# A linear-attention layer with a mixture of experts: the experts end with the first batch, and the first heads' rounded operands are made in the experts' stage

## The chip, the cores and the metric

The kernel runs on one core of a Trainium2 chip. The metric is the device time of one execution in microseconds (us). A core has five engines with queues of their own: PE (TensorE, matrix products; PEld is its weight load), DVE (VectorE), ACT (ScalarE), POOL (GpSimd) and SP (SyncE, which issues the transfers here). They wait for each other through semaphores only. TensorE's granted clock is one of two levels, 1.2 or 2.4 GHz; a mean of 0.58 over a stretch is the share of the upper one.

## What is computed

The input is x[4, 512, 256]: four batches of 512 tokens. Everything is float32.

```python
xn = layernorm(x)
# s: gated delta rule, 16 heads of 128
q, k, v = silu(conv4(xn @ W_qkv))            # causal convolution of four taps per channel
q, k = l2norm(q) / sqrt(128), l2norm(k)
beta = sigmoid(xn @ W_b);  g = -exp(A_log) * softplus(xn @ W_a + dt_bias)
for t: S = S * exp(g[t]); delta = (v[t] - k[t] @ S) * beta[t]; S += outer(k[t], delta); o[t] = q[t] @ S
s = rmsnorm(o * silu(xn @ W_z)) * norm_weight @ W_out
# g: eight experts of 176 units, two per token, and a shared one of 352
g = silu(sum_e comb[e] * (silu(xn @ w_gate[e]) * (xn @ w_up[e])) @ w_down[e] + shared(xn))
out = x + s * g
```

## The kernel before, in words

There are two blocks of instruction streams, with all engines meeting between them: `front` and `mixer`.

`front` normalises the tokens, turns them (`xnT`, also stored to memory), makes the decays and the experts' weights per token, and then runs `Moe`, the experts' stage. A float32 product is made of three products of rounded halves: an operand's upper half is a rounding copy on ScalarE (`XH`, `WH`, `HH`), the lower half a subtraction on GpSimd (`XL`, `WL`, `HL`), and TensorE does lower x upper, upper x lower and upper x upper. `Moe` goes over four batches (`tb`) and in each over 14 tiles of 128 hidden units (`i`): 56 tiles, each with two projections of six matmuls (L238), a SILU on ScalarE (L169), products and a scan of one head's decays on VectorE (L186 to L199), `HL` on GpSimd (L228) and the down projection (L252). The rounded tokens have two buffers, used in turn by the batches. `store` writes a batch's gate.

`mixer` treats 64 pairs of batch and head, called heads here, in a software pipeline written out by hand: `for t in range(LAST)` on every engine, with the order of the work inside a step set by the order of the calls. In step t head a1 = t-1 is projected (`project`, L771: key, query, value, six matmuls each) and convolved (`tap0` on ScalarE, L1039; three taps on VectorE, L1222); head a2 = t-2 is turned (`turn_k`, `turn_q`, `turn_v`, L777), its Gram matrices made (`grams`, L798) and masked (`masked`, L1240). `turn_v` comes last in a step, since its bank is free only after the fourth `masked`. From step 16 (`DEPTH`) on, head hc = t-16 runs its four chunks of the state: `solve` (L887), `outputs` (L898, L902), `state` on VectorE (L1260 for the first chunk, L1264 after), `state_in` (L874), `residual` on VectorE (L1250). Steps 1 to 15 without a state are called the fill here, the steps after 64 the drain.

The triangular systems of eight heads at a time (a group) are inverted on VectorE: 31 columns, two operations each (L1308, L1310), then a copy of the inverse (L1317). `COLUMNS` cuts the columns into pieces; `eliminate(c)` does one piece, four places to a step, and a group takes up four of every eight steps. The first place of a step is ahead of `state` of chunk 0.

SyncE issues all transfers in order: in a step the decays of head t-1 (`decays`, L645, L646), the spill of head t-3 (L659, which waits for GpSimd's scaled V), the projection weights of head t+1 (L638, L639), and later the masked blocks.

Of the kernel before, what the change touches and what calls it, by code (L numbers as in the profile page):

```python
# [4 lines left out]
FP32 = mybir.dt.float32  # L5
# [48 lines left out]
class Moe:  # L54
# [3 lines left out]
    def __init__(self, nc, ctx, st, D, PS, ident4, xnT, combT, s_ev0, s_ev1, s_cc, s_ng):  # L58
        self.nc, self.D, self.PS, self.xnT, self.combT, self.ident4 = nc, D, PS, xnT, combT, ident4
# [12 lines left out]
        self.EB, self.E = sb("eb", [P, 2, NTOK]), sb("e", [P, 2, NTOK])  # L72
# [7 lines left out]
    def first_weights(self, sp):  # L80
        for i in range(3):
            sp.dma_start(self.WR[:, i, :], self.D["moe_w"][i]).then_inc(self.s_raw[i], 16)

# [5 lines left out]
    def sync(self, sp):  # L89
# [8 lines left out]
        for n in range(NBATCH * NHT):  # L98
# [17 lines left out]
    def store(self, sp, tb):  # L116
        sp.wait_ge(self.s["my"], 2 * tb + 2)
        sp.dma_start(self.D["gate"][tb].rearrange("(c p) d -> p c d", p=P),
                     self.GT[:, tb % 2]).then_inc(self.s_ms[tb % 2], 16)
# [8 lines left out]
    def split_tokens(self, act, tb):  # L128
        for k in range(KT_):
            if tb >= 2:  # L130
                act.wait_ge(self.s["mu"], NHT * (tb - 1))
            else:
                act.wait_ge((self.s_ev0, self.s_ev1)[k], tb + 1)
            self.nc.scalar.activation(self.XH[:, tb % 2, k, :], self.xnT[:, k, NTOK * tb:NTOK * tb + NTOK],
                                      ACT.Copy).then_inc(self.s["xh"], 1)
# [6 lines left out]
    def scalar(self, act):  # L142
# [34 lines left out]
    def vector(self, dve):  # L177
        nc, S = self.nc, self.s
        for n in range(NBATCH * NHT):
# [15 lines left out]
            for a in self.heads(n):  # L195
# [3 lines left out]
                nc.vector.tensor_tensor_scan(out=self.E[:, a % 2], data0=self.EB[:, a % 2], data1=self.ident4[:],  # L199
                                             initial=0.0, op0=ALU.mult, op1=ALU.add).then_inc(S["sc"], 1)  # L200

    def gpsimd(self, pool):
        nc, S = self.nc, self.s

        def tokens(tb):
            for k in range(KT_):
                pool.wait_ge(S["xh"], KT_ * tb + k + 1)
                nc.gpsimd.tensor_tensor(self.XL[:, tb % 2, k, :], self.xnT[:, k, NTOK * tb:NTOK * tb + NTOK],
# [22 lines left out]
    def tensor(self, pe):  # L231
# [26 lines left out]
        for n in range(NBATCH * NHT):  # L258
# [11 lines left out]
            if i < NEXP_T:  # L270
                last = nc.tensor.matmul(PS[6 + n % 2][:], self.SEL[0:SELR, i, :],
                                        self.combT[:, NTOK * tb:NTOK * tb + NTOK], start=True, stop=True)
# [7 lines left out]
def front(nc, ctx, T, D, PS):  # L280

    st = ExitStack()
    with st:
# [29 lines left out]
        moe = Moe(nc, ctx, st, D, PS, ident4, xnT, combT, s_ev0, s_ev1, s_cc, s_ng)  # L313
# [253 lines left out]
COLUMNS = (0, 1, 4, 5, 9, 10, 11, 12, 15, 16, 17, 19, 22, 22, 24, 26, BL - 1)  # L567
# [6 lines left out]
def mixer(nc, ctx, T, D, PS):  # L574
# [3 lines left out]
    def sb(name, shape, dtype=FP32):  # L578
# [9 lines left out]
    XH, XL = sb("xh", [P, 2, KT_, NTOK], FP32R), sb("xl", [P, 2, KT_, NTOK], FP32R)  # L588
    W = sb("w", [P, 2, KT_, 3, P]); WZ = sb("wz", [P, 2, KT_, P]); CW = sb("cw", [P, 4, 3 * NTAP])
    WH, WL = sb("wh", [P, 2, KT_, 3, P], FP32R), sb("wl", [P, 2, KT_, 3, P], FP32R)  # L590
# [16 lines left out]
    for n, k in (("w", 2), ("eb", 2), ("sp", 2), ("ld", 2), ("t6", 2), ("wz", 2), ("wo", 3)):  # L607
# [21 lines left out]
    with nc.Block() as block:  # L629

        @block.sync
        def _(sp):
# [71 lines left out]
            sp.dma_start(XF[:], rows(0)).then_inc(S["xf"], 16)  # L704
            weights(0)
            for t in range(LAST):
# [4 lines left out]
                if live(t + 1):  # L711
                    weights(t + 1)
# [22 lines left out]
                if t % NH == NH - 3 and t + 3 < NHD:  # L735
                    b = (t + 3) // NH
                    sp.wait_ge(S["xl"], KT_ * b)
# [21 lines left out]
        def _(pe):  # L759
            def project(a, j):  # L760
                m = 3 * a + j
                if j == KEY:
                    pe.wait_ge(S["wl"], a + 1)
                    if a % NH == 0:
                        pe.wait_ge(S["xl"], KT_ * (a // NH + 1))
                if m >= 2:
                    pe.wait_ge(S["tap"], 3 * (m - 1))
                x = a // NH % 2
# [238 lines left out]
        def _(act):  # L1007
# [13 lines left out]
            def split_tokens(b):  # L1021
                act.wait_ge(S["xf"], 16 * (b + 1))
                if b >= 2:
                    act.wait_ge(S["pj"], 3 * NH * (b - 1))
                for k in range(KT_):
                    nc.scalar.activation(XH[:, b % 2, k, :], XF[:, k, :], ACT.Copy).then_inc(S["xh"], 1)
# [100 lines left out]
            split_tokens(0)  # L1127
            for t in range(LAST):
                a1, a2, up, hc, yq, yh = t - 1, t - 2, t - DEPTH + 1, t - DEPTH, t - DEPTH - 1, t - DEPTH - 2
                if t < DEPTH:  # L1130
# [14 lines left out]
                    split_weights(t)  # L1145
# [66 lines left out]
        def _(dve):  # L1212
# [106 lines left out]
            for t in range(LAST):  # L1319
                a1, a2, hc, yq, yh = t - 1, t - 2, t - DEPTH, t - DEPTH - 1, t - DEPTH - 2  # L1320

                def eliminate(c):
                    g, k = divmod(4 * t + c - 41, 4 * GH)
# [3 lines left out]
                if t < DEPTH:  # L1327
                    eliminate(0)
                    if live(a1):
                        conv(a1, KEY, (1, 2, 3))  # L1330
                    if live(a2):
                        factors(a2)
                    eliminate(1)
# [5 lines left out]
                    eliminate(2)  # L1339
# [5 lines left out]
                    eliminate(3)  # L1345
# [9 lines left out]

                if live(hc):
# [5 lines left out]
                eliminate(1)  # L1362
# [12 lines left out]
                eliminate(2)  # L1375
# [12 lines left out]
                eliminate(3)  # L1388
# [6 lines left out]
        def _(pool):  # L1395
# [5 lines left out]
            def split_tokens(b):  # L1401
                for k in range(KT_):
                    pool.wait_ge(S["xh"], KT_ * b + k + 1)
                    nc.gpsimd.tensor_tensor(XL[:, b % 2, k, :], XF[:, k, :], XH[:, b % 2, k, :].bitcast(FP32),
# [9 lines left out]
            split_tokens(0)  # L1414
            for t in range(LAST):
# [12 lines left out]
                if live(t):  # L1428
# [20 lines left out]
def build(nc, D):  # L1449
# [14 lines left out]
    with ctx:  # L1464
        T = {}

        def sb(name, shape):
            T[name] = ctx.enter_context(nc.sbuf_tensor(name, shape, FP32))

        sb("ident", [P, P]); sb("ident4", [P, NTOK])  # L1470
# [42 lines left out]
```

## Time and profile before

| | us |
|---|---|
| median of the runs (2) | 1854.14 |
| lowest, highest | 1853.86, 1854.43 |
| the profiled execution | 1860.65 |
| its span, first to last instruction | 1858.9 |
| TensorE busy in it | 1572.5 |
| VectorE busy | 1187.6 |
| ScalarE busy | 963.3 |
| GpSimd busy | 675.9 |

The span is what the trace covers; the execution's own time has a little around it. Busy times are sums of an engine's instructions; matmuls are pipelined, so their durations overlap a little. In a timeline a row has the start, the duration, the engine, the line of the kernel, the operation, what is written and read, the shapes, and in brackets how long the engine sat idle before it and what ended that.

### The profile page before, as it was taken

What the parts mean: (1) busy time and instruction counts of PE and PEld (TensorE: products, weight loads), DVE (VectorE), ACT (ScalarE), POOL (GpSimd) and SP (SyncE); (2) the same over time, 40 slices, a digit from 0 to 9 for tenths busy, and PEclk for the clock granted to TensorE, in tenths of its full rate; (3) what the DMA queues carried; (4) which work ended last, traced back from release to release, by engine and by line L of the source; (5) the groups of instructions that cost most, each with busy time, mean ns of one, the idle gap of its engine ahead of it and who ended that gap; (6) DMA issues with size and microseconds to landing.
All of it is one profiled execution on the core that took longest, in us unless ns stands there. A gap on an engine that the chain in (4) does not pass through costs nothing.

```text
span 1858.9 us, 34079 instructions
## 1 busy us (share of the span) xinstructions
PE 1572.5 (85%) x11488; PEld 1312.0 (71%) x11488; DVE 1187.6 (64%) x2464; ACT 963.3 (52%) x3139; POOL 675.9 (36%) x615
## 2 busy tenths in 40 slices
PE   4589999666665799899899899889999988988987
PEld 4367887544444578787788778778778877876775
DVE  6555555354468479768867976886797698545222
ACT  2332222244343566576666667667666766733442
POOL 0354232333233344444453444344443443411111
PEclk9989999876677799899999999999999999977999
DMA  3254444433343565666586585567567655644331
GB/s 122 77 164 137 147 133 142 142 105 105 111 141 119 180 221 173 213 217 184 176 253 185 179 253 179 188 205 221 182 206 224 205 194 178 191 129 153 93 118 46
DMA packets 257116, 306.25 MB, mean 165 GB/s; under 512 B 116272, under 2 KB 200880, under 8 KB 240560
## 3 DMA queue, kind: packets, MB, share of 16 engines
q1 hardware_dynamic: 256944, 304.08, 52.4%
q8 instruction: 93, 1.52, 0.3%
q14 instruction: 79, 0.65, 0.1%
HBM read 188.41 MB, written 115.61 MB: 164 GB/s over the span
## 4 chain that ended last, share of the span: by engine, by line
PE 41%; DVE 24%; ACT 8%; issue 7%; POOL 0%; DMA 0%; ACTq 0%; DVEq 0%; POOLq 0%
PE bank L771 10%; DVE mix_acc L1222 8%; DVE mix_xt L1310 5%; PE bank L911 5%; DVE mix_tmp L1308 5%; PE bank L798 4%; PE bank L777 4%; PE bank L827 3%; ACT mix_jk L1016 3%; PE bank L874 3%; PE bank L887 3%; DVE mix_big L1240 2%; PE bank L862 2%; PE bank L892 2%; DVE mix_r L1250 1%
## 5 line engine op out<-in xcount | busy, mean ns | idle before, releaser
L1222 DVE SCALAR_TENSOR_TENSOR mix_acc<-bank,mix_cw,mix_acc 128x511 f32<-128x511 f32 (+2 forms) x576 | 429.3, 745 | 107.1 <-ACT mix_acc L1039 96.7
L1039 ACT ACTIVATE mix_acc<-bank,mix_cw 128x512 f32<-128x512 f32 x192 | 131.7, 686 | 153.8 <-PE bank L771 143.8
L771 PE MATMUL bank<-mix_xh,mix_wl 128*128 128x512 f32 x384 | 188.5, 491 | 19.3 <-POOL mix_wl L1430 15.1
L1440 POOL TENSOR_TENSOR mix_rs<-mix_rs,mix_half 128x4 f32<-128x4 f32 x64 | 67.1, 1048 | 347.7 <-DVE mix_rs L1279 347.7
L798 PE MATMUL bank<-mix_big 128*128 128x256 f32 x512 | 151.0, 422 | 26.3 <-ACTq L1072 26.3
L1436 POOL TENSOR_TENSOR mix_big<-mix_big,mix_cb 128x512 f32<-128x512 f32 x64 | 81.2, 1269 | 251.8 <-PE bank L798 251.8
L771 PE MATMUL bank<-mix_xh,mix_wh 128*128 128x512 f32 x384 | 169.9, 442 | 0.0
L771 PE MATMUL bank<-mix_xl,mix_wh 128*128 128x512 f32 x384 | 168.2, 438 | 0.0
L911 PE MATMUL bank<-mix_wo,mix_yt 128*128 128x256 f32 x512 | 156.6, 411 | 1.4 <-ACT mix_yt L1125 1.4
L1108 ACT ACTIVATE mix_dl<-bank 128x128 f32<-128x128 f32 x256 | 70.9, 277 | 166.5 <-PE bank L887 165.5
L874 PE MATMUL bank<-mix_st,mix_big 128*128 128x128 f32 x384 | 90.7, 319 | 64.7 <-DVE mix_st L1260 53.5
L1250 DVE SCALAR_TENSOR_TENSOR mix_r<-bank,ncum,mix_ld 128x128 f32<-128x128 f32 x192 | 66.5, 346 | 114.8 <-PE bank L874 114.8
L1421 POOL TENSOR_TENSOR mix_kk<-mix_kk,mix_half 128x4 f32<-128x4 f32 x64 | 64.7, 1010 | 198.4 <-DVE mix_be L1234 198.4
L798 PEld LDWEIGHTS bank<-mix_big 128*128 128x128 f32 x512 | 100.1, 215 | 47.2 <-ACTq L1072 35.7
L228 POOL TENSOR_TENSOR moe_hl<-moe_h,moe_hh 128x512 fp32r<-128x512 f32 x56 | 75.9, 1357 | 155.0 <-ACT moe_hh L158 155.0
L1264 DVE SCALAR_TENSOR_TENSOR mix_st<-mix_st,gc,bank 128x128 f32<-128x128 f32 x128 | 44.5, 348 | 136.2 <-PE bank L898 135.2
L827 PE MATMUL bank<-mix_wz,mix_xb 128*128 128x128 f32 x1024 | 126.5, 277 | 0.0
L1430 POOL TENSOR_TENSOR mix_wl<-mix_w,mix_wh 128x768 fp32r<-128x768 f32 x64 | 119.6, 1870 | 6.4 <-ACT mix_wh L1032 6.4
L827 PEld LDWEIGHTS bank<-mix_wz,mix_xb 128*128 128x128 f32 x1024 | 121.5, 195 | 0.0
L1310 DVE TENSOR_TENSOR mix_xt<-mix_xt,mix_tmp 128x31 f32<-128x31 f32 (+15 forms) x248 | 115.0, 464 | 8.5
L874 PEld LDWEIGHTS bank<-mix_st,mix_big 128*128 128x128 f32 x384 | 64.3, 196 | 79.0 <-DVE mix_st L1260 57.2
L186 DVE TENSOR_TENSOR moe_h<-bank,moe_sg 128x512 f32<-128x512 f32 x56 | 38.7, 691 | 125.3 <-issue 54.3
(175 smaller groups left out, 4193.0 us busy)
## 6 DMA issues: line engine op xcount, KB each, us to landing
spill_scratch<-mix_big SPq DMA_DIRECT2D x64, 1024.0 KB, 4.8
mix_ld<-spill_scratch SPq DMA_DIRECT2D x64, 1024.0 KB, 6.2
mix_w<-in_W_heads SPq DMA_DIRECT2D x64, 384.0 KB, 5.3
moe_eb<-eg_rows_scratch SPq DMA_DIRECT2D x64, 256.0 KB, 3.7
decay_scratch<-moe_e SPq DMA_DIRECT2D x64, 256.0 KB, 2.1
mix_e<-decay_scratch SPq DMA_DIRECT2D x64, 256.0 KB, 2.9
mix_cb<-cum_rows_scratch SPq DMA_DIRECT2D x64, 256.0 KB, 3.7
masked_scratch<-mix_big SPq DMA_DIRECT2D x64, 256.0 KB, 2.4
```

Source lines behind the costliest of these rows:

```text
L771: last = nc.tensor.matmul(PJ[m % 2][:], w[:, a % 2, k, j, :], v[:, x, k, :], start=(i == 0), stop=(i == len(parts) - 1))
L798: nc.tensor.matmul(B_t[:, 256 * (c % 2):256 * (c % 2) + 256], BIG[:, k, chunk(c)], BIG[:, k:q + 1:q - k, chunk(c)], start=True, stop=True) ...
L827: last = nc.tensor.matmul(B_l[:, chunk(c)], xb[:, k, chunk(c)], WZ[:, n % 2, k, :], start=(k == 0), stop=(k == KT_ - 1))
L874: nc.tensor.matmul(B_c[:, chunk(1)], key(n)[:, chunk(c)], ST[:, c % 2], start=True, stop=True).then_inc(S["ks"], 1)
L911: nc.tensor.matmul(B_y[c // 2][:, DM * (c % 2):DM * (c % 2) + DM], YT[:, n % 2, chunk(c)], WO[:, n % 3, :], start=(h == 0 and c % 2 == 0), ...
L1039: nc.scalar.activation(ACC[:, j], PJ[m % 2][:], ACT.Copy, scale=CW[:, a % 4, NTAP * j + 3:NTAP * j + 4]).then_inc(S["t0"], 1)
L1222: nc.vector.scalar_tensor_tensor(out=ACC[:, j, i:NTOK], in0=PJ[m % 2][:, 0:NTOK - i], scalar=CW[:, a % 4, NTAP * j + 3 - i:NTAP * j + 4 - ...
L1250: nc.vector.scalar_tensor_tensor(out=R[:], in0=B_c[:, chunk(1)], scalar=ncum[:, u:u + 1], in1=LD[:, n % 2, VV, chunk(c)], op0=ALU.mult, op ...
L1308: link(nc.vector.tensor_tensor(prod, bc(NB[:, j:j + 1, j + 1:BL], [P, j + 1, m]), bc(XT[:, 0:j + 1, j:j + 1], [P, j + 1, m]), ALU.mult))
L1310: ins = nc.vector.tensor_tensor(XT[:, 0:j + 1, j + 1:BL], XT[:, 0:j + 1, j + 1:BL], prod, ALU.subtract)
L1430: nc.gpsimd.tensor_tensor(WL[:, t % 2], W[:, t % 2], WH[:, t % 2].bitcast(FP32), ALU.subtract).then_inc(S["wl"], 1)
L1436: nc.gpsimd.tensor_tensor(g, g, CB[:, a2 % 2], ALU.mult).then_inc(S["qg"], 1)
```

## The change

1. `Moe` takes the batches in the order 1, 2, 3, 0 (`tokens_of`), so that the last one, `tb` = 3, is batch 0, whose rounded tokens lie in buffer 1. `XH`, `XL` and the mixer's weight tiles `W`, `CW`, `WH`, `WL` with their semaphores are made in `build` and shared by both blocks. The mixer no longer loads and splits batch 0's tokens; its buffer index is turned by one.
2. The weights of heads 0 and 1 are loaded at tile 6 of the last batch, rounded by ScalarE at tiles 9 and 11, and GpSimd makes their lower halves at tiles 10 and 12. The mixer's own loads and splits begin with head 2.
3. To make room, the experts' `H`, `EB` and `E` lie over the spent token tile `X`, and `SG` over `SQ`.
4. In the fill `turn_v` of head t-3 is called after the key projection of step t, where it was the last call of step t-1. In step 16 it is the first call.
5. `COLUMNS` has twenty pieces for sixteen, and a step five places for four. The piece at the first place is cut in two, and the second half runs at a new place: in the fill after the key's taps, later between `state` of chunk 0 and `residual` of chunk 1. The other pieces keep their places and columns. The columns ahead of `state` in the four steps of a group are 2, 1, 1, 1 for 4, 3, 3, 5, and behind it 2, 2, 2, 4.

The diff, cut to its core:

```diff
-        self.XH, self.XL = sb("xh", [P, 2, KT_, NTOK], FP32R), sb("xl", [P, 2, KT_, NTOK], FP32R)
-        self.SG, self.H = sb("sg", [P, 2, NTOK]), sb("h", [P, 3, NTOK])
+        self.XH, self.XL = T["XH"], T["XL"]
+        spent = X[:].rearrange("p t d -> p (t d)")
+        tiles = spent[:, 0:7 * NTOK].rearrange("p (n t) -> p n t", t=NTOK)
+        self.H, self.EB, self.E = tiles[:, 0:3], tiles[:, 3:5], tiles[:, 5:7]
+        self.SG = SQ[:].rearrange("p c d -> p (c d)").rearrange("p (n t) -> p n t", t=NTOK)
...
+    def tokens_of(tb):
+        b = (tb + 1) % NBATCH
+        return slice(NTOK * b, NTOK * b + NTOK)
...
+            if i == 6 and tb == NBATCH - 1:
+                for p in range(2):
+                    sp.dma_start(self.T["W"][:, p], self.D["W_heads"][p][:, :, 0:3, :]).then_inc(self.T["s_w"][p], 16)
+                    sp.dma_start(self.T["CW"][:, p], self.D["conv"][p]).then_inc(self.T["s_w"][p], 16)
...
+            if tb == NBATCH - 1 and i in (9, 11):
+                p = (i - 9) // 2
+                act.wait_ge(self.T["s_w"][p], 32)
+                nc.scalar.activation(self.T["WH"][:, p], self.T["W"][:, p], ACT.Copy).then_inc(self.T["s_wh"], 1)
...
+            if tb == NBATCH - 1 and i in (10, 12):
+                p = (i - 10) // 2
+                pool.wait_ge(self.T["s_wh"], p + 1)
+                nc.gpsimd.tensor_tensor(self.T["WL"][:, p], self.T["W"][:, p], self.T["WH"][:, p].bitcast(FP32),
+                                        ALU.subtract).then_inc(self.T["s_wl"], 1)
...
-COLUMNS = (0, 1, 4, 5, 9, 10, 11, 12, 15, 16, 17, 19, 22, 22, 24, 26, BL - 1)
+COLUMNS = (0, 1, 4, 5, 7, 9, 10, 11, 12, 13, 15, 16, 17, 19, 20, 22, 22, 24, 26, 27,
+           BL - 1)
...
-            sp.dma_start(XF[:], rows(0)).then_inc(S["xf"], 16)
-            weights(0)
...
-                if live(t + 1):
+                if live(t + 1) and t:
                     weights(t + 1)
...
                     if live(a1):
                         project(a1, KEY)
+                    if live(t - 3):
+                        turn_v(t - 3)
                     if live(a2):
                         turn_k(a2)
                         turn_q(a2)
...
-                    if live(a2):
-                        turn_v(a2)
                     continue
 
+                if t == DEPTH:
+                    turn_v(t - 3)
                 if live(hc):
                     solve(hc, 0)
...
-            split_tokens(0)
...
-                    split_weights(t)
+                    if t >= 2:
+                        split_weights(t)
...
-                    g, k = divmod(4 * t + c - 41, 4 * GH)
+                    g, k = divmod(5 * t + c - 52, 5 * GH)
...
                     eliminate(0)
                     if live(a1):
                         conv(a1, KEY, (1, 2, 3))
+                    eliminate(1)
                     if live(a2):
                         factors(a2)
-                    eliminate(1)
+                    eliminate(2)
...
                 if live(hc):
                     state(hc, 0)
 
+                eliminate(1)
                 if live(hc):
                     residual(hc, 1)
...
-                if live(t):
+                if live(t) and t >= 2:
                     pool.wait_ge(S["wh"], t + 1)
```

## Rows read from the trace of the kernel before

**Rows 1.** Head of the profile's page: the span and the instructions in it.

```profile
span 1858.9 us, 34079 instructions
```

**Rows 2.** Windows by stage: length, engines' busy us, clock, DMA share, GB/s.

```profile
65.00:355.00 290.00, 273.00 (x1402) 218.13 (x1402) 153.23 (x164) 83.74 (x154) 110.36 (x74) 0.98 0.45 141
...
390.93:546.42 155.49, 102.78 (x306) 72.22 (x305) 75.90 (x148) 61.91 (x200) 50.73 (x48) 0.65 0.40 119
...
647.66:1621.00 973.34, 896.54 (x7619) 775.23 (x7618) 748.94 (x1677) 654.12 (x2247) 420.58 (x393) 0.98 0.64 201
```

**Rows 3.** Timeline of the mixer's start, 358 to 369 us.

```profile
358.52 0.59 SPq L704 DMA_DIRECT2D mix_xf<-xnT_scratch  x1
...
364.15 2.49 POOL L1404 TENSOR_TENSOR mix_xl<-mix_xf,mix_xh 128x512 fp32r<-128x512 f32 x2 [5.03 <-ACT mix_xh L1026]
...
366.60 1.80 POOL L1430 TENSOR_TENSOR mix_wl<-mix_w,mix_wh 128x768 fp32r<-128x768 f32 x1
...
368.45 0.80 PE L771 MATMUL bank<-mix_xh,mix_wl 128*128 128x512 f32 x1 [14.42 <-POOL mix_wl L1430]
```

**Rows 4.** Timelines of one step of the fill, engine by engine, 464 to 488 us.

```profile
466.29 0.87 DVE L1240 SCALAR_TENSOR_TENSOR mix_big<-bank,mix_bb,mix_e 128x256 f32<-128x256 f32 x2
...
467.30 0.63 PE L777 MATMUL bank<-ident,mix_vt 128*128 128x128 f32 x4 [2.44 <-DVE mix_big L1240]
...
469.71 0.63 PE L771 MATMUL bank<-mix_xh,mix_wh 128*128 128x512 f32 x1
...
470.96 0.59 ACT L1076 ACTIVATE mix_big<-bank 128x512 f32<-128x512 f32 x1
...
471.69 1.08 PE L777 MATMUL bank<-ident,mix_big 128*128 128x128 f32 x4 [1.36 <-ACT mix_big L1076]
...
483.49 1.80 PE L798 MATMUL bank<-mix_big 128*128 128x256 f32 x4
...
486.68 0.87 DVE L1240 SCALAR_TENSOR_TENSOR mix_big<-bank,mix_bb,mix_e 128x256 f32<-128x256 f32 x2
```

**Rows 5.** Waits of the fill (368 to 648 us): total us, times, longest.

```profile
PE bank L777 <- DVE mix_big L1240: 39.3, 14, 4.9
```

**Rows 6.** Windows of three steps of the fill, from key projection to key projection.

```profile
428.86:447.25 18.39, 11.93 (x41) 8.39 (x40) 9.07 (x17) 7.74 (x25) 6.33 (x6) 0.72 0.43 122
467.69:488.08 20.39, 14.00 (x41) 9.76 (x40) 9.08 (x17) 7.74 (x25) 6.35 (x6) 0.58 0.36 110
583.95:602.04 18.09, 11.19 (x41) 8.07 (x40) 15.66 (x33) 7.74 (x25) 6.35 (x6) 0.79 0.46 153
```

**Rows 7.** Timelines of TensorE and VectorE in a group's last step, 930 to 932 us.

```profile
930.24 0.49 PE L874 MATMUL bank<-mix_st,mix_big 128*128 128x128 f32 x2 [2.94 <-DVE mix_st L1260]
...
930.76 0.35 DVE L1250 SCALAR_TENSOR_TENSOR mix_r<-bank,ncum,mix_ld 128x128 f32<-128x128 f32 x1 [0.58 <-PE bank L874]
...
931.96 0.39 PE L887 MATMUL bank<-mix_r,mix_big 128*128 128x128 f32 x2
```

**Rows 8.** Waits of the steady part (648 to 1621 us).

```profile
PE bank L874 <- DVE mix_st L1260: 43.9, 26, 3.0
```

**Rows 9.** Windows of two steps with the same piece of elimination.

```profile
903.60:925.29 21.69, 19.52 (x159) 16.86 (x158) 17.85 (x42) 13.41 (x47) 8.90 (x9) 0.92 0.58 191
1223.17:1243.26 20.09, 17.91 (x159) 15.61 (x158) 17.86 (x42) 13.41 (x47) 8.89 (x9) 1.00 0.62 207
```

**Rows 10.** Timelines of VectorE and GpSimd in an elimination, 862 to 865 us.

```profile
862.68 0.34 DVE L1308 TENSOR_TENSOR mix_tmp<-mix_nb,mix_xt 128x175 f32<-128x175 f32 x1
...
864.00 1.14 POOL L1412 TENSOR_TENSOR mix_big<-mix_big,mix_kk 128x512 f32<-128x512 f32 x1
...
864.27 1.08 DVE L1308 TENSOR_TENSOR mix_tmp<-mix_nb,mix_xt 128x192 f32<-128x192 f32 x1
```

**Rows 11.** GpSimd in an experts' tile; issue of the mixer's weights (KB, us to landing).

```profile
335.68 1.28 POOL L228 TENSOR_TENSOR moe_hl<-moe_h,moe_hh 128x512 fp32r<-128x512 f32 x1 [3.51 <-ACT moe_hh L158]
...
mix_w<-in_W_heads SPq DMA_DIRECT2D x64, 384.0 KB, 5.3
```

More of the change, by code:

```diff
@@ L198, in vector @@
                     dve.wait_ge(self.s_de[a % 2], 16 * (a // 2))
-                nc.vector.tensor_tensor_scan(out=self.E[:, a % 2], data0=self.EB[:, a % 2], data1=self.ident4[:],
+                nc.vector.tensor_tensor_scan(out=self.E[:, a % 2], data0=self.EB[:, a % 2], data1=self.T["ident4"][:],
                                              initial=0.0, op0=ALU.mult, op1=ALU.add).then_inc(S["sc"], 1)
@@ L271, in tensor @@
                 last = nc.tensor.matmul(PS[6 + n % 2][:], self.SEL[0:SELR, i, :],
-                                        self.combT[:, NTOK * tb:NTOK * tb + NTOK], start=True, stop=True)
+                                        self.combT[:, self.tokens_of(tb)], start=True, stop=True)
             last.then_inc(S["mu"], 1)
@@ L587, in mixer @@
     XF = sb("xf", [P, KT_, NTOK]); xb = sb("xb", [P, KT_, NTOK])
-    XH, XL = sb("xh", [P, 2, KT_, NTOK], FP32R), sb("xl", [P, 2, KT_, NTOK], FP32R)
-    W = sb("w", [P, 2, KT_, 3, P]); WZ = sb("wz", [P, 2, KT_, P]); CW = sb("cw", [P, 4, 3 * NTAP])
-    WH, WL = sb("wh", [P, 2, KT_, 3, P], FP32R), sb("wl", [P, 2, KT_, 3, P], FP32R)
+    XH, XL, W, CW, WH, WL = (T[n] for n in ("XH", "XL", "W", "CW", "WH", "WL"))
+    WZ = sb("wz", [P, 2, KT_, P])
     E = sb("e", [P, 2, NTOK]); CB = sb("cb", [P, 2, NTOK])
@@ L606, in mixer @@
         "rsp", "y", "yt", "yte", "wos", "yo", "gx", "res", "st", "jk", "dv", "t6z", "pz", "po")}
-    for n, k in (("w", 2), ("eb", 2), ("sp", 2), ("ld", 2), ("t6", 2), ("wz", 2), ("wo", 3)):
+    S.update(w=T["s_w"], wh=T["s_wh"], wl=T["s_wl"])
+    for n, k in (("eb", 2), ("sp", 2), ("ld", 2), ("t6", 2), ("wz", 2), ("wo", 3)):
         S[n] = [ctx.enter_context(nc.semaphore(f"x_{n}{i}")) for i in range(k)]
@@ L736, in _ @@
                     b = (t + 3) // NH
-                    sp.wait_ge(S["xl"], KT_ * b)
+                    if b >= 2:
+                        sp.wait_ge(S["xl"], KT_ * (b - 1))
                     sp.dma_start(XF[:], rows(b)).then_inc(S["xf"], 16)
@@ L763, in project @@
                     pe.wait_ge(S["wl"], a + 1)
-                    if a % NH == 0:
-                        pe.wait_ge(S["xl"], KT_ * (a // NH + 1))
+                    if a % NH == 0 and a:
+                        pe.wait_ge(S["xl"], KT_ * (a // NH))
                 if m >= 2:
                     pe.wait_ge(S["tap"], 3 * (m - 1))
-                x = a // NH % 2
+                x = (a // NH + 1) % 2
                 parts = [(w, v, k) for k in range(KT_) for w, v in ((WL, XH), (WH, XL), (WH, XH))]
@@ L1021, in split_tokens @@
             def split_tokens(b):
-                act.wait_ge(S["xf"], 16 * (b + 1))
+                act.wait_ge(S["xf"], 16 * b)
                 if b >= 2:
@@ L1338, in _ @@
                         masked(a2, 1)
-                    eliminate(2)
+                    eliminate(3)
                     if live(a1):
@@ L1344, in _ @@
                         masked(a2, 3)
-                    eliminate(3)
+                    eliminate(4)
                     continue
@@ L1361, in _ @@
                     conv(a1, KEY, (1, 2))
-                eliminate(1)
+                eliminate(2)
                 if live(hc):
@@ L1374, in _ @@
                     conv(a1, QRY, (1, 2))
-                eliminate(2)
+                eliminate(3)
                 if live(hc):
@@ L1387, in _ @@
                     conv(a1, VAL, (1, 2, 3))
-                eliminate(3)
+                eliminate(4)
                 if live(hc):
@@ L1465, in build, with sb @@
         T = {}
-        def sb(name, shape):
-            T[name] = ctx.enter_context(nc.sbuf_tensor(name, shape, FP32))
+        def sb(name, shape, dtype=FP32):
+            T[name] = ctx.enter_context(nc.sbuf_tensor(name, shape, dtype))
+        sb("XH", [P, 2, KT_, NTOK], FP32R); sb("XL", [P, 2, KT_, NTOK], FP32R)
+        sb("W", [P, 2, KT_, 3, P]); sb("CW", [P, 4, 3 * NTAP])
+        sb("WH", [P, 2, KT_, 3, P], FP32R); sb("WL", [P, 2, KT_, 3, P], FP32R)
+        T["s_w"] = [ctx.enter_context(nc.semaphore(f"x_w{i}")) for i in range(2)]
+        T["s_wh"], T["s_wl"] = (ctx.enter_context(nc.semaphore(f"x_{n}")) for n in ("wh", "wl"))
         sb("ident", [P, P]); sb("ident4", [P, NTOK])
```

23 lines of the change are left out of this document (11 added, 12 removed), and 2 rows, old and new, of the table S.

## The prediction, made before the changed kernel was run

> **What bounds the kernel now.** I began with the head of the page: the profiled execution spans 1858.9 us [rows 1] and took 1860.65 us, so 1.75 us lie outside the span; the median of the runs shown is 1854.14 us, 6.5 us below the profiled run. All sums below are made against the span and are carried over with these two differences.
>
> Then I read the stretches one by one [rows 2]. The experts' stage has TensorE busy for 273.0 of 290.0 us at a clock of 0.98: nothing outside TensorE is worth much there. The stretch of the mixer's first heads, in which no state runs yet, is another thing: in 155.5 us TensorE is busy for 102.8 and VectorE for 75.9, so nobody is full; it is a loop of waits, and the granted clock is 0.65. A step beside the first eliminations has VectorE busy for 15.66 of 18.09 us [rows 6]. The long steady part has TensorE at 896.5 of 973.3 us, clock 0.98. So what can be won lies at the front of the mixer, in its fill, and in the few steady steps in which TensorE waits.
>
> **The start of the mixer.** Its engines begin at 358.52 us, SyncE with the load of the tokens [rows 3]. Then come ScalarE's two rounded halves, GpSimd's two remainders (2.49 us), GpSimd's remainder of the first weights (1.80 us), and only at 368.45 us TensorE's first projection, after 14.42 us of idleness that this remainder ended [rows 3]. The change leaves none of this chain: tokens and two heads' weights are ready when the experts' stage ends. The first projection starts at about 358.5 us, 9.9 us sooner. I keep 9 as the other end, should the first step's decays, now first in SyncE's queue, be felt.
>
> What is added to the experts' stage I cost at nothing. Two 384 KB loads land 5.3 us after their issue [rows 11], and ScalarE asks for them three tiles later; a tile takes 290.0/56 = 5.2 us [rows 2], so the wait on `s_w` finds them there. GpSimd sits idle for 3.51 us in a tile before `HL` [rows 11]; the remainder of 1.80 us [rows 3] fits in, and two are added. ScalarE's two roundings are shorter than GpSimd's remainders. Behind the two new waits stand the tile's SILU on ScalarE and `HL` on GpSimd, for which TensorE's down projection waits: without that cover each would cost up to the 1.80 us, 4 us in all. The order of the batches and the tiles laid over spent ones change no instruction.
>
> **The fill.** Each step goes round one loop [rows 4]. `masked` of the last chunks ends at 467.16 (466.29 + 0.87); TensorE, idle for 2.44 us, then turns V (467.30), does the six key matmuls, ScalarE takes its first tap and copies the values (470.96, 0.59 us), and K is turned at 471.69: 4.53 us from `masked` to `turn_k`. In the new order the key projection goes ahead of `turn_v`. It can run as soon as the second Grams are issued, which end at 485.29 (483.49 + 1.80), while `masked` ends at 487.55 (486.68 + 0.87): turn and six matmuls take from 467.30 to 470.34 (469.71 + 0.63), 3.0 us, of which the turn is 0.63, so the six need 2.4 and are just done when `masked` is. From there: 0.14 us hand-over, 1.08 us for the turn (that of K at 471.69, at the lower level), 0.05 and 0.59 us for the values, 0.14 us: 2.0 us instead of 4.53, a gain of 2.5; with a turn of 0.63 us, as at 467.30, 3.0. I take 2.6. The two waits that are moved do no harm: `values` on ScalarE already stood behind the first tap of the key, and GpSimd's V, SyncE's spill and the weight load behind it come 1.9 us after `masked` instead of 3.8.
>
> TensorE's wait for `masked` occurs 14 times, 39.3 us in all [rows 5]; the last stays, since step 16 begins with `turn_v` as step 15 ended with it. Of the 13 others, eight are in steps without elimination: 8 x 2.6 = 20.8. Five lie beside eliminations, where VectorE is busy for 15.66 of 18.09 us [rows 6], so at most 2.4 can go; I take 2.0, as the piece that is now behind the key's taps falls where VectorE waits for the squares: 10. Then the clock: two steps with the same work take 20.39 us at 0.58 and 18.39 us at 0.72 [rows 6]. Grams, key projection and turn now follow each other without a gap, so I add 3 us for a little more of the upper level (2.4 GHz). Fill: 34 us. The ends: 24, if the steps stay at 0.58 (17.8 us instead of a mean of 155.5/8 = 19.4 for seven of them, and 12 for the rest), and 60, if the clock comes up.
>
> **The split eliminations.** In a group's last step VectorE copies the first state only after five columns and the copy of the inverse; TensorE waits 2.94 us for it (930.24), then VectorE idles 0.58 us for `state_in` before `residual` (930.76), and `solve` follows at 931.96 after the query projection [rows 7]. Split, one column stands ahead of the state and four with the copy behind it. VectorE's work is the same, but the 0.58 us go: `residual` ends at 930.5 instead of 931.1. TensorE, its state there in time, has done the query projection by then and runs `solve` at 930.6: 1.4 us sooner, and TensorE is what bounds the rest of that step. In the three steps before it VectorE bounds, and each gains the 0.58 us only, say 0.55. New is a wait of `residual` behind the second piece, with `factors` and the key's taps queued after it and `solve` waiting on TensorE: it is inside these figures. Per group 3 x 0.55 + 1.4 = 3.1, six groups in the steady part: 18. All 26 waits for the first state there come to 43.9 us [rows 8], but most of that is VectorE's to keep. A step with such a wait can also lose the clock: 21.69 us at 0.92 against 20.09 us at 1.00 for the same work [rows 9], 1.6 us; I take three of these as recovered, 5. Steady: 23 us; the ends are 10 (half of the splits, none of the clock) and 29 (18 + 7 x 1.6). The eighth group, in the drain, I take at nothing: with no projections there, the shorter first piece can end before the state's matmul has, and then no more than the 0.58 us is won or lost in a step; the ends are 1 us either way.
>
> **Sum.** 9.9 + 34 + 23 = 67 us: span 1792, run 1793.7, and 6.5 less for the median: 1787 us.
>
> **The rivals.** *The clock comes up in the fill* (0.16). From 0.58 to 0.72 a step lost 2.0 us [rows 6]; to 1.00 it could lose 4 more. Half of the way from 0.65, 2.8 us in eight steps, is 22: 1765 us. For it: the waits that go are TensorE's; against it: two other idle stretches stay in each step, 1.4 us or so before `turn_k` among them. The Trainium skill, TensorE: Matmul & The Clock Gate, Part 1, says that the throttled state is the default and activity releases it; by that rule this rival is the one to expect, and the trace agrees in that its fullest stretches stand at 0.98 [rows 2].
>
> *The fill gives half* (0.17): the key projection, at the lower level, is late for `turn_v`, or VectorE's queue of eliminations sets the pace. For it: the 2.4 us against 2.3 us of cover above are even, and 15.66 us are near. The fill's 34 become 13 + 0: 1808 us.
>
> *The eliminations give nothing* (0.10): `residual` waits as long as `state` did. Without the 23: 1810 us. Against it: the 0.58 us are plain idle time.
>
> *Slower* (0.04): the pieces that now stand between `state` and `residual` run beside GpSimd's wide products. Next to one (864.00) an elimination product takes 1.08 us, where 0.34 us is usual [rows 10]. Ten columns per group, 20 operations, are moved; if all were stretched by 0.7 us, 14 us per group, seven groups: 98 - 67, so 1885 us. It decides from a mean stretch of 0.5 us on. Against it: GpSimd's products lie beside the piece as it is, and hold up as many operations on whichever side of the state these are. The Trainium skill, SBUF — State Buffer, Who interferes with whom, says that a VectorE instruction with two SBUF inputs and a GpSimd one that reads SBUF block each other fully; the trace agrees.
>
> **How the numbers follow.** The forecast has 0.50, the rivals 0.16, 0.17, 0.10 and 0.04; 0.03 is left for a mixture that ends near 1830. The range goes from the high clock to the missing eliminations, 1763 to 1812 us, and leaves out some 2 in 10, the slower case and the far sides of the two rivals at its ends. About 2% is what a measurement of this kernel can tell from no change; below 1817 us lie the forecast, the first two rivals and part of the third: faster 0.86, within 2% 0.10, slower 0.04.
>
> **What would show it.** The first projection within 1 us of the mixer's first instruction; in the fill a wait of `turn_v` for `masked` near zero or behind the key matmuls, and steps of 16 to 18 us; in a group's last steps no wait of `state_in` over 0.5 us and no 0.58 us ahead of `residual`. The forecast is wrong if the fill's steps stay near 19 us, if their clock rises over 0.85, or if `residual` moves later than it is now.

## The result, and the profile after

The changed kernel takes 1756.26 us (median of 2 runs, 1754.87 to 1757.65) against 1854.14 us: a ratio of 0.9472, 95% interval 0.9431 to 0.9513. It is faster by 98 us. The forecast was 1787 us with a range from 1763 to 1812: the direction held, the gain was half as large again as forecast.

The heads of the two pages (span; granted clock in 40 equal slices), before and after:

```profile
PEclk9989999876677799899999999999999999977999
```

```profile
span 1753.1 us, 34077 instructions
...
PEclk9989999987877999999999999999999999999999
```

The 6s and 7s of slices 9 to 14 are the fill. The two 7s of slices 36 and 37 lie in the drain. After, the fill's slices stand at 7 or 8 and the drain's at 9. A granted clock is given as a part of the upper level: a stretch wholly at the lower level has 0.50, as the key projection of [rows 4] has (468 to 470 us before). The line of the kernel before was on its page when the prediction was made.

The same in windows (length, busy us of PE, PEld, DVE, ACT, POOL, clock, DMA share, GB/s), cut at the first key projection, at that of head 15, at that of head 63 and at the end. Before:

```profile
0.00:368.45 368.45, 296.34 (x1505) 238.89 (x1505) 198.46 (x248) 104.15 (x190) 122.45 (x98) 0.97 0.42 133
368.45:647.66 279.21, 183.11 (x636) 130.75 (x637) 159.62 (x313) 117.42 (x370) 93.18 (x87) 0.71 0.42 126
647.66:1603.26 955.60, 879.13 (x7468) 760.05 (x7466) 737.82 (x1652) 641.99 (x2203) 414.42 (x387) 0.98 0.64 202
1603.26:1858.90 255.64, 213.93 (x1887) 182.31 (x1885) 91.64 (x251) 99.73 (x378) 45.84 (x45) 0.88 0.36 113
```

After:

```profile
0.00:360.55 360.55, 300.13 (x1505) 239.11 (x1505) 198.56 (x248) 103.74 (x189) 122.36 (x95) 0.98 0.42 133
360.55:594.45 233.90, 159.42 (x637) 116.31 (x637) 159.80 (x313) 118.42 (x369) 92.58 (x89) 0.82 0.49 153
594.45:1515.47 921.02, 867.05 (x7468) 748.05 (x7466) 734.55 (x1652) 641.51 (x2203) 412.57 (x386) 1.00 0.66 210
1515.47:1753.10 237.63, 196.81 (x1887) 168.34 (x1885) 90.39 (x251) 99.77 (x378) 45.53 (x45) 0.96 0.39 121
```

| stretch | forecast gain | measured gain (profiled runs) |
|---|---|---|
| up to the first key projection | 9.9 | 7.9 |
| fill, heads 0 to 14 | 34 | 45.3 |
| steady, heads 15 to 62 | 23 | 34.6 |
| from head 63 on | 0 | 18.0 |
| sum | 67 | 105.8 |

Read along the rows: VectorE's, ScalarE's and GpSimd's busy times are within 4 us of each other on both sides. TensorE issues the same matmuls in the last three rows and is busy for 24, 12 and 17 us less in them. A higher clock shortens a matmul, a shorter wait does not; and the clock is up in all three.

**Start.** Mixer start after (timeline):

```profile
360.51 0.52 POOL L1422 MEMSET mix_t<- 128x512 f32 x1 [6.38 <-POOLq L336]
...
360.55 0.76 PE L793 MATMUL bank<-XH,WL 128*128 128x512 f32 x1 [4.67 <-PEq L336]
```

TensorE begins 0.04 us after GpSimd: the chain of [rows 3] is gone. But the mixer itself begins at 360.51 instead of 358.52.

**Fill.** One step after, around `turn_v` (timeline of four engines; lines of DVE, PE and ACT):

```profile
411.45 0.40 PE L793 MATMUL bank<-XH,WH 128*128 128x512 f32 x1
...
412.60 0.87 DVE L1264 SCALAR_TENSOR_TENSOR mix_big<-bank,mix_bb,mix_e 128x256 f32<-128x256 f32 x2
...
413.61 0.63 PE L799 MATMUL bank<-ident,mix_vt 128*128 128x128 f32 x4 [1.76 <-DVE mix_big L1264]
...
414.28 0.60 ACT L1100 ACTIVATE mix_big<-bank 128x512 f32<-128x512 f32 x1 [1.70 <-PE bank L799]
...
415.02 0.63 PE L799 MATMUL bank<-ident,mix_big 128*128 128x128 f32 x4 [0.78 <-ACT mix_big L1100]
```

From the end of `masked` (413.47) to `turn_k` (415.02) it is now 1.55 us, against 4.53 in [rows 4]. The key projection is over well ahead of `masked` (411.85), since at the upper level its six matmuls take 1.7 us; TensorE still waits 1.76 us for `masked`. All waits of the kind in the fill come to 21.8 us, against 39.3 [rows 5]; the first Grams' wait for ScalarE's queries is now the largest (two groups of the waits, 360 to 594 us):

```profile
PE bank L820 <- ACTq L1096: 25.9, 14, 1.9
PE bank L799 <- DVE mix_big L1264: 21.8, 14, 4.0
```

**A group's last step** after (VectorE, then TensorE):

```profile
861.55 0.29 DVE L1284 COPY mix_st<-bank 128x128 f32<-128x128 f32 x1
...
865.53 1.05 DVE L1341 COPY mix_xi<-mix_xt 128x1024 f32<-128x1024 f32 x1
866.50 0.34 DVE L1274 SCALAR_TENSOR_TENSOR mix_r<-bank,ncum,mix_ld 128x128 f32<-128x128 f32 x1
```

```profile
863.58 0.49 PE L896 MATMUL bank<-mix_st,mix_big 128*128 128x128 f32 x2
...
866.90 0.49 PE L909 MATMUL bank<-mix_r,mix_big 128*128 128x128 f32 x2 [1.44 <-DVE mix_r L1274]
```

The state is copied at once, `state_in` waits for nothing, and the wait has moved to `solve` and is halved: 1.44 for 2.94 us [rows 7]. Counted from the step's key projection (861.65 here, 925.29 before), `residual` starts at 4.85 instead of 5.47 us and `solve` at 5.25 instead of 6.67.

### The profile page after: what moved, and what is told of

It reads as the page before. It is cut to its first block, busy times and chain, and to the rows that moved or that the text cites. A ratio compares the mean times of both kernels' runs of the same rounds, so it can differ in the third digit from the quotient of the medians.

```text
span 1753.1 us, 34077 instructions
## 1 busy us (share of the span) xinstructions
PE 1523.4 (87%) x11488; PEld 1271.8 (73%) x11488; DVE 1183.3 (67%) x2464; ACT 963.4 (55%) x3137; POOL 673.0 (38%) x613
## 4 chain that ended last, share of the span: by engine, by line
PE 37%; DVE 25%; ACT 7%; issue 6%; DMA 2%; SPq 1%; POOL 1%; ACTq 0%; DVEq 0%; POOLq 0%
DVE mix_acc L1246 9%; PE bank L793 7%; PE bank L933 5%; DVE mix_xt L1334 5%; DVE mix_tmp L1332 4%; PE bank L849 4%; PE bank L799 3%; PE bank L820 3%; PE bank L909 3%; ACT mix_jk L1040 3%; PE bank L896 2%; DVE mix_big L1264 2%; PE bank L884 2%; DVE mix_r L1274 2%; PE bank L914 2%
## 5 line engine op out<-in xcount | busy, mean ns | idle before, releaser
L1246 DVE SCALAR_TENSOR_TENSOR mix_acc<-bank,CW,mix_acc 128x511 f32<-128x511 f32 (+2 forms) x576 | 429.1, 745 | 52.5 <-ACT mix_acc L1063 42.1
L793 PE MATMUL bank<-XH,WL 128*128 128x512 f32 x384 | 181.9, 474 | 9.6 <-PEq L336 4.7
L1063 ACT ACTIVATE mix_acc<-bank,CW 128x512 f32<-128x512 f32 x192 | 131.7, 686 | 89.5 <-PE bank L793 79.6
L793 PE MATMUL bank<-XH,WH 128*128 128x512 f32 x384 | 161.4, 420 | 0.0
L793 PE MATMUL bank<-XL,WH 128*128 128x512 f32 x384 | 160.7, 419 | 0.0
L250 POOL TENSOR_TENSOR moe_hl<-x_tok,moe_hh 128x512 fp32r<-128x512 f32 x56 | 76.0, 1358 | 152.3 <-ACT moe_hh L171 152.3
L203 DVE TENSOR_TENSOR x_tok<-bank,sq 128x512 f32<-128x512 f32 x56 | 38.7, 692 | 126.1 <-issue 56.0
L186 ACT ACTIVATE sq<-bank 128x512 f32<-128x512 f32 x56 | 33.3, 594 | 159.7 <-PE bank L260 159.7
L1332 DVE TENSOR_TENSOR mix_tmp<-mix_nb,mix_xt 128x31 f32<-128x31 f32 (+15 forms) x248 | 112.8, 455 | 5.5 <-DMA mix_nb<-masked_scratch 1.8
L1455 POOL TENSOR_TENSOR WL<-W,WH 128x768 fp32r<-128x768 f32 x62 | 116.4, 1878 | 0.0
```

The lines of the kernel that those rows point to most:

```text
L250: nc.gpsimd.tensor_tensor(self.HL[:, n % 3], self.H[:, n % 3], self.HH[:, n % 3].bitcast(FP32), ALU.subtract).then_inc(S["hl"], 1)
L793: last = nc.tensor.matmul(PJ[m % 2][:], w[:, a % 2, k, j, :], v[:, x, k, :], start=(i == 0), stop=(i == len(parts) - 1))
L1063: nc.scalar.activation(ACC[:, j], PJ[m % 2][:], ACT.Copy, scale=CW[:, a % 4, NTAP * j + 3:NTAP * j + 4]).then_inc(S["t0"], 1)
L1246: nc.vector.scalar_tensor_tensor(out=ACC[:, j, i:NTOK], in0=PJ[m % 2][:, 0:NTOK - i], scalar=CW[:, a % 4, NTAP * j + 3 - i:NTAP * j + 4 - ...
L1332: link(nc.vector.tensor_tensor(prod, bc(NB[:, j:j + 1, j + 1:BL], [P, j + 1, m]), bc(XT[:, 0:j + 1, j:j + 1], [P, j + 1, m]), ALU.mult))
L1455: nc.gpsimd.tensor_tensor(WL[:, t % 2], W[:, t % 2], WH[:, t % 2].bitcast(FP32), ALU.subtract).then_inc(S["wl"], 1)
```

## Experiments: the parts alone

Two theories had to be told apart. By the first, the gain beyond the sum is TensorE's clock: the change takes long waits away, and the clock falls less often. By the second it is in the waits themselves, which the prediction sized too small, and the clock merely follows.

The experiments ran on three chips. The kernel before had medians of 1857.6, 1858.0 and 1860.1 us there, 13 runs each, so the two runs of 1854 were a little quick.

**`turn_v` alone**

```diff
                         project(a1, KEY)
+                    if live(t - 3):
+                        turn_v(t - 3)
```

> The kernel before with one part of the change alone: turn_v moved behind the next key projection. Theory (the parts add up; each stage's gain has one cause): the whole of the fill's gain is here, 45 us from the first key projection to that of head 15, nothing before the first projection, steady part and drain as before (955.6 and 255.6 us from the key projection of head 15 to that of head 63, and from there to the end): 1854 - 45 = 1809 us. Rival (the fill's gain is partly the split pieces that run beside heads 9 to 13): 34 us from the steps without elimination only, 1820 us. Second rival (the clock of the drain is luck of the execution): the drain's 255.6 us come out some 10 us shorter here too.

Measured: 1807.81 us, ratio 0.9762 (0.9715 to 0.9810). Fill 227.3 us (before 279.2), steady 956.2, tail 255.6, the five elimination steps of the drain 90.1 us again. The fill's whole gain is this move's: 52 us in this execution, more than the 45.3 of the whole change.

**The split eliminations alone**

```diff
-                    g, k = divmod(4 * t + c - 41, 4 * GH)
+                    g, k = divmod(5 * t + c - 52, 5 * GH)
...
+                eliminate(1)
                 if live(hc):
                     residual(hc, 1)
```

> The kernel before with another part alone: the 20 shorter elimination pieces and their five places. Theory: this is the cause of the steady part's 35 us and of the drain's 18 us (two short waits in place of one long one keep the clock up): 1854 - 53 = 1801 us, and the drain's five elimination steps take 75 us at a clock near 0.9 instead of 90 us at 0.6 to 0.9. Rival (the drain's clock was luck, or came from the turn_v move or the start through the phase of the work): the drain stays at 255 us and the kernel gains 35 us, 1819 us. Fill within 3 us of before.

Measured: 1811.32 us, ratio 0.9745 (0.9694 to 0.9796). Steady 920.3 us, 35.3 less; fill 279.6, as before; tail 245.1, 10.5 less, with the five elimination steps at 78.8 us. The time lies between the two expectations. The split makes the steady part's gain and most of the drain's; 10 of the 18 us, not all, so some of the 18 was luck of that execution.

**The start alone**

```diff
+        self.XH, self.XL = T["XH"], T["XL"]
...
-            sp.dma_start(XF[:], rows(0)).then_inc(S["xf"], 16)
-            weights(0)
```

> The kernel before with the start alone: batches of the experts rotated, rounded tokens shared, first two heads' weights split in the experts' stage. Theory: the first key projection starts 8 us sooner and nothing else changes: 1846 us; the experts' stage ends 2 us later than before, by 3 to 4 ns on every matmul of 512 columns. Rival (the 2 us are chance of one execution): 10 us sooner, 1844 us, with 512-column matmuls of the same duration as before.

Measured: 1846.46 us, ratio 0.9945 (0.9922 to 0.9968); first key projection at 360.8 us. The experts' 512-column matmuls take 395 instead of 391 ns. The three parts alone gain 49.8, 46.2 and 11.1 us, 107 in all, against 98 us of the whole change in the result and 91 on a later chip (below): they add up within what separates those two.

## Experiments: clock or wait

**The fill filled.** The kernel before, with TensorE kept at work while it waits:

```diff
+            def fill(bank, n):
+                for _ in range(n):
+                    nc.tensor.matmul(bank[:, 0:P], ident[:], ident[:], start=True, stop=True)
...
+                        fill(B_y[1], 8)
                         turn_v(a2)
```

> The kernel before, its order and its waits unchanged, with extra matmuls of the identity into a bank that the fill does not use, issued by TensorE ahead of the four waits of each fill step (8 ahead of turn_v, 4 ahead of turn_k, 2 ahead of turn_q, 6 ahead of the first Grams). They compute nothing that is used. Theory of the clock (the fill is slow because TensorE is at its lower level): the granted clock in the fill goes from 0.65 to over 0.9 and a step without elimination from 19.4 to about 15 us, so 35 to 45 us in all: 1814 us. Theory of the waits (the loop of waits sets the step, the clock only follows): the step stays within 0.5 us of 19.4 or grows by the extra matmuls, 1850 to 1865 us, whatever the clock.

Measured: 1812.66 us, ratio 0.9771 (0.9734 to 0.9809). No wait was taken out, and matmuls were added; the kernel gained 45 us. The seven steps of heads 2 to 8 (windows), in the order: before, changed, `turn_v` alone, this one.

```profile
390.93:527.94 137.01, 90.88 (x269) 63.82 (x267) 63.44 (x119) 54.17 (x175) 44.38 (x42) 0.64 0.38 115
```

```profile
378.94:485.42 106.48, 72.06 (x267) 52.75 (x267) 62.65 (x119) 54.99 (x177) 44.72 (x42) 0.82 0.46 148
```

```profile
386.92:492.25 105.33, 71.49 (x267) 52.66 (x267) 62.67 (x119) 54.81 (x176) 44.66 (x42) 0.84 0.47 149
```

```profile
389.23:495.47 106.24, 87.57 (x549) 75.90 (x548) 63.14 (x119) 54.20 (x175) 44.60 (x42) 1.00 0.49 148
```

With the old order and a clock of 1.00 a step takes 106.24/7 = 15.18 us instead of 19.57: the clock alone is worth 4.4 us in a step, more than the wait that the change removes.

**The drain filled.** The kernel before with whole pieces:

```diff
+                if drain:
+                    pe.wait_ge(S["tap"], 9 * NHD)
+                    fill(PJ[0], 6)
                 if live(hc):
                     state_in(hc, 1)
```

> The kernel before, with 6 extra matmuls of the identity (0.22 us each at the upper level) ahead of the state matmul in the drain's five elimination steps, into a bank that is no longer used; they compute nothing that is used, and the elimination pieces stay whole. Those five steps took 84 to 90 us in the runs with whole pieces and 75 to 79 us with split ones. Theory of the clock: the wait stays as long (first state late by 1.2 to 2.4 us) but the clock stays near 1.00, and the five steps take 72 to 77 us: 13 us off, some 1844 us. Theory of the waits (the split is worth what it takes off the wait): 84 to 92 us, no change in time.

Measured: 1843.26 us, ratio 0.9914 (0.9889 to 0.9940). The profiled execution was the slowest of the ten, 1853.27 us, with a steady part of 964 us; its tail took 239.6 us for 255.6, and the five steps 73.6 us for 90.2. One of them before (TensorE's timeline, and the window of the step):

```profile
1656.26 0.80 PE L874 MATMUL bank<-mix_st,mix_big 128*128 128x128 f32 x2 [2.14 <-DVE mix_st L1260]
1657.50 0.80 PE L887 MATMUL bank<-mix_r,mix_big 128*128 128x128 f32 x2 [0.44 <-DVE mix_r L1250]
```

```profile
1656.26:1676.86 20.60, 18.26 (x118) 15.68 (x118) 8.31 (x21) 5.67 (x21) 2.23 (x2) 0.60 0.19 56
```

The same step changed:

```profile
1566.39 0.49 PE L896 MATMUL bank<-mix_st,mix_big 128*128 128x128 f32 x2 [0.54 <-DVE mix_st L1284]
1568.32 0.49 PE L909 MATMUL bank<-mix_r,mix_big 128*128 128x128 f32 x2 [1.44 <-DVE mix_r L1274]
```

```profile
1566.39:1581.60 15.21, 12.75 (x118) 11.06 (x119) 7.68 (x22) 5.21 (x20) 2.06 (x2) 0.89 0.25 72
```

And with the old pieces and extra matmuls:

```profile
1662.64 1.60 PE L917 MATMUL bank<-ident 128*128 128x128 f32 x12
1664.85 0.49 PE L874 MATMUL bank<-mix_st,mix_big 128*128 128x128 f32 x2 [0.61 <-DVE mix_st L1268]
```

```profile
1664.85:1679.32 14.47, 12.86 (x130) 11.09 (x130) 8.32 (x21) 5.68 (x21) 2.23 (x2) 1.00 0.25 80
```

Before, one idle stretch of 2.14 us and a short one of 0.44, 2.58 us in all; the same matmuls then take 0.80 us each pair instead of 0.49, and the step 20.60 us at 0.60. Changed, the idle time is 0.54 + 1.44 = 1.98 us, 0.6 less, with no piece over 1.44: 15.21 us at 0.89, 5.4 less. Filled, `state_in` is as late as ever (it starts 16.43 us behind the one before it, 16.42 before), and the step takes 14.47 us at 1.00. What the split gives here is mostly the clock, not the wait. The windows of all five steps, before and changed, say the same:

```profile
1639.84:1730.00 90.16, 76.58 (x590) 65.60 (x590) 40.17 (x110) 27.82 (x103) 10.77 (x10) 0.73 0.42 130
```

```profile
1552.05:1626.69 74.64, 61.93 (x590) 53.67 (x590) 38.92 (x110) 27.85 (x103) 10.44 (x10) 0.91 0.50 154
```

TensorE is idle for 13.6 us in them before (90.16 - 76.58) and for 12.7 after; with the same 590 matmuls it is busy for 14.7 us less. Whole pieces do not lose the clock each time, though: in one other execution (the tokens in front, below), this same step, behind an idle stretch of 1.50 us, took 14.47 us at 1.00 without extra matmuls.

**The drain's old pieces in the changed kernel**

```diff
+                    if 0 <= g < GROUPS - 1 and k < len(COLUMNS) - 1:
+                        invert(g, k, COLUMNS)
...
+                        if g == GROUPS - 1 and k < len(OLD) - 1:
+                            invert(g, k, OLD)
```

> The changed kernel with the last group's elimination, all of it in the drain, put back to its 16 pieces and four places; all else stays changed. Theory (the split makes the drain's gain): its five elimination steps go from 74.7 back to 84 to 90 us, so 1766 to 1771 us. Rival (the phase in which the drain begins makes it): 75 us as in the changed kernel, 1756 us.

Measured: 1765.74 us, ratio 0.9502 (0.9454 to 0.9550), the five steps 88.6 us. The time alone does not settle it, for the changed kernel itself took 1756 us in the result and 1769 on a later chip (below). The five steps do: over all profiled executions, whole pieces without extra matmuls took 83.0, 84.2, 88.6, 89.3, 90.1 and 90.2 us, split ones 74.6, 78.8 and 79.0.

**The changed kernel filled**

```diff
+                        fill(B_y[1], 6)
                         turn_v(t - 3)
...
+                if drain:
+                    fill(PJ[0], 4)
                 if live(hc):
                     solve(hc, 1)
```

> The changed kernel with extra matmuls of the identity ahead of TensorE's waits in the fill (6 ahead of turn_v, 3 ahead of turn_k, 3 ahead of turn_q, 6 ahead of the first Grams) and in the drain's five elimination steps (3 ahead of the state matmul, 4 ahead of the solve behind it). They compute nothing that is used. Theory of the clock: a fill step without elimination takes 12.6 us at 1.00 instead of 15.2 us at 0.82 (the same kernel before with extra matmuls took 15.18 us at 1.00, less the 2.6 us that the turn_v move was priced at), the drain's five steps 71 instead of 75 us: 1756 - 18 - 4 - 3 = 1731 us. Theory that the move of turn_v is worth less once the clock is up: the fill step stays near 14.2 us, what the best steps of the changed kernel take: 1756 - 7 - 4 = 1745 us. Should the waits rule: 1756 us or a little more.

Measured: 1742.08 us, ratio 0.9371 (0.9332 to 0.9410), quicker than both kernels. The seven steps of the fill:

```profile
379.49:471.90 92.41, 85.12 (x519) 72.28 (x519) 62.50 (x119) 55.00 (x177) 44.75 (x42) 1.00 0.54 170
```

13.20 us a step, between the two expectations. With both orders at 1.00, the move of `turn_v` is worth 15.18 - 13.20 = 1.98 us in a step. Of the 4.36 us that a step gained in the change (19.57 to 15.21) the other 2.4 are the clock's rise from 0.64 to 0.82, if the move is priced at the upper level. The steps beside the eliminations (heads 9 to 13) gained little, 82.5 for 84.3 us: there VectorE is busy for 74.2 of the 82.5 us. The drain's five steps took 71.7 us; against the 73.6 of whole pieces, also filled, the split is worth 1.8 us as a wait (73.56 - 71.74).

## Experiments: the tokens' place

**The kernel before with the tokens in front**

```diff
+        sb("XH", [P, 2, KT_, NTOK], FP32R); sb("XL", [P, 2, KT_, NTOK], FP32R)
...
+        self.XH, self.XL = T["XH"], T["XL"]
```

> The kernel before with one thing of the change's memory layout: the rounded tokens of the experts lie at the front of SBUF, as in the changed kernel, and nothing is laid over spent tiles. In every kernel with the changed start the experts' 512-column matmuls have a mean of 395 ns, in every other one 391 ns, and a tile takes 4.82 against 4.76 us. Theory of the place: 395 ns and 4.82 us here, 2 to 3 us more in all than the kernel before, which is within its spread. Rival (what is laid over the spent tiles, or the two heads' loads, slows them): 391 ns and 4.76 us, as before.

Measured: 1860.07 us, ratio 1.0005 (0.9974 to 1.0035). One group of the projections' matmuls, upper x upper, in the third and fourth batch (count, busy us, mean ns), before and here:

```profile
L238 PE MATMUL bank<-moe_xh,moe_wh 128*128 128x512 f32 x97 | 37.7, 389 | 0.0
```

```profile
L238 PE MATMUL bank<-XH,moe_wh 128*128 128x512 f32 x96 | 38.1, 397 | 0.0
```

All three groups together have 391 ns before and 395 here, and most tiles go from 4.79 to 4.85 us. The places in SBUF do it; not what lies over the spent tiles, and not the added loads, for neither is in this kernel. Which tile's place counts is not shown: with `XH` and `XL` in front, all tiles behind them moved too.

**The filled kernel with the tokens further back, and the changed kernel beside it**

```diff
         sb("beta", [P, 2 * P]); sb("ncum", [P, 2 * P]); sb("gc", [P, 2 * P]); sb("nw", [P, 1])
+        sb("XH", [P, 2, KT_, NTOK], FP32R); sb("XL", [P, 2, KT_, NTOK], FP32R)
```

> The changed kernel with the extra matmuls in fill and drain, and the rounded tokens placed behind the other tiles that both stages share instead of ahead of them. Theory of the place: the experts' 512-column matmuls change from 395 ns, back to 391 ns if this is a place like the old one, and the first key projection starts 2 us sooner: 1740 us. Rival: 395 ns, 1742 us, as with the tokens in front.

> The changed kernel itself, on the same chip as its version with extra matmuls. By both theories some 1756 us, 14 us above that version; what is looked for is how far its executions spread.

Measured: 1746.56 us, ratio 0.9386 (0.9342 to 0.9430), with 395 ns: this place is no better, and what makes a place good stays open. The changed kernel itself took 1769.21 us on that chip, ratio 0.9508 (0.9466 to 0.9549), so the extra matmuls are worth 23 us there. Its profile has one cause of the 13 us over the first 1756; whether the chip has a part in the rest, no run shows. One step of the drain, in the changed kernel's first profile and in this one:

```profile
1610.30:1626.69 16.39, 12.66 (x124) 11.04 (x118) 5.81 (x18) 5.68 (x21) 2.13 (x3) 0.90 0.65 180
```

```profile
1615.23:1636.85 21.62, 17.90 (x124) 15.49 (x118) 5.80 (x18) 5.68 (x21) 2.12 (x3) 0.61 0.51 146
```

It is the same code, with the same wait ahead of `solve` (3.0 us in both). In one execution the clock stays up for most of it, in the other it falls, and the step takes 5.2 us more.

## Why the prediction was right and wrong, step by step

**The step that failed is the price of TensorE's clock.** It was put at 3 us in the fill, 5 in the steady part and nothing in the drain, 8 in all. The runs showed some 17, 12 and 14 us in its place, 43 in all: 35 of the 39 us by which the gain between the profiles, 106 us, went beyond the forecast 67. (The median came out only 31 us below the forecast, since the last correction, 6.5 us, was wrong the other way.) The waits themselves were sized within some 6 us in each stage. None of the three signs of being wrong came up, although the time left the range: they watched the fill and `residual`, not the drain.

**Start: right but for 2 us.** Chain and cover were as argued: the added loads and splits hold up no tile. The term of 9.9 was 7.9, since the experts end later: two projections of six matmuls in each tile, each 4 ns longer, are 0.05 us a tile, and 56 tiles make 2.7 us; 2.0 showed. Over all profiles the mixer began at 356.6 to 358.7 us with the old places and at 360.4 to 362.3 with the others. That tiles get other places was passed over with the words "change no instruction".

**Fill: the mechanism right, the clock mis-sized.** 34 us became 45.3. The move was priced at 2.6 us in a step from the hand-over; it is worth 1.98 at the upper level. The eight steps without elimination gained 34.5 us instead of 20.8, the five beside it 7.7 instead of 10; the rest lies in head 14's step, 3.0. What failed here is the 3 us for "a little more of the upper level": at 2.4 us in seven steps alone the clock was worth 17. The rival of the clock coming up had the clock right, half of the way from 0.65 to 1.00, at 2.8 us a step for 2.4; it offered 22 us more in all, and 11 came. That its 1765 us is near the result is in part luck, for the steady part and the drain gave 30 us that it did not have. By the Trainium skill, TensorE: Matmul & The Clock Gate, Part 1, activity is what releases the throttled state; the filled fill shows it, 0.64 to 1.00 with nothing but idle time taken up. The sign against this rival, "two other idle stretches stay in each step", kept the clock at 0.82 and no higher.

**Steady: both terms too small.** By steps at a clock of 1.00 the four steps of a group gained 0.84, 0.56, 1.24 and 1.31 us on the mean (20.14, 19.90, 20.09 and 21.18 before; 19.30, 19.34, 18.85 and 19.87 after, in that order), 4.0 a group and 24 in all; forecast were 3.1 and 18. The last step's 1.4 was nearly met, and `residual` and `solve` moved as worked out; of the three others, two gained more than VectorE's idle 0.58 us, a point that no run settled. The remaining 11 us are some 12 of the clock instead of 5, less what the steps between the groups lost: before, four of the six third steps and three of the six last ones took 1.6 to 2.6 us longer than their like at 1.00; after, none. No run filled the steady part, so these 12 us are read from steps at either clock and not tested. This is the window of a third step after, beside [rows 9]:

```profile
842.80:861.65 18.85, 18.11 (x160) 15.54 (x158) 17.88 (x42) 13.42 (x47) 8.80 (x9) 1.00 0.67 220
```

**Drain: the largest miss.** "The eighth group, in the drain, I take at nothing", with ends of 1 us either way, was nearly right for the wait, 1.8 us, and left out the clock. The five steps gained 10 us on the mean of the profiles (87.6 to 77.5) and 15.5 in this execution, so without the wait the clock was worth some 8 and 14; another 2.5 us came from later steps, where the clock's falls differ from execution to execution. The slices of the page had shown it, and the same argument had been made for the steady part a sentence before: a step with such a wait can lose the clock. It was never carried to the stage where TensorE has the least to do.

**Slower: no.** The two elimination lines of VectorE take 228.0 us before and after; 74 of 496 operations were over 0.7 us before, 76 after. In sum the eliminations are stretched no more than they were.

**The last correction** went astray too: 6.5 us were taken off because two runs were quicker than the profiled one. In 39 later runs the kernel before had medians of 1857.6 to 1860.1, so the profiled run was the ordinary one.

## What to carry to other kernels

Price a wait of TensorE twice: for its length, and for what the clock does behind it. Look for that in every stage where TensorE is not full, the drain too, by comparing steps of the same work at different clocks. Where the waits can't go, matmuls whose result nobody reads, issued ahead of them into a free bank, hold the clock up: they gave 45 us to the kernel before without a change in its order, and 14 to 23 to the changed one (14 between two chips, 23 on one).

## What had not been expected of the hardware

- In the drain before, one idle stretch of 2.14 us was followed by some 17 us at the lower level, although TensorE was busy for 18.26 of the next 20.60 us; 0.54 and 1.44 us with a matmul between, in the changed kernel, left the same step at a clock of 0.89.
- Whether the clock falls behind the same wait, and for how long, differs between executions of one kernel: 16.39 us at 0.90 or 21.62 us at 0.61 for one step.
- The places of tiles in SBUF changed the mean of the experts' 512-column matmuls from 391 to 395 ns, in every run that had the tokens elsewhere.
